# VectorE's set-up moved between the last embedding tiles, and the factors' expansion behind the turn of the normed rows

## The diff under test

`stage2` on TensorE issues the turn of pair p+2 before the factors' expansion of pair p-1 instead of behind it. On VectorE the loop over embedding tiles ends one pair earlier; `mask_queries` comes before the last tile but one and `destinations` before the last tile, the wait for the weights ahead of both. The first pair's normed rows are written `xn` first and `x0` afterwards, behind the last tile's statistics; `stage2(-2)`, which did only these rows on VectorE, falls away.

```diff
@@ -916,10 +916,10 @@
                     turn_factors(p - 1)
                 if live(p + 1):
                     values(p + 1)
+                if live(p + 2):
+                    turn_norm(p + 2)
                 if live(p - 1):
                     expand_factors(p - 1)
-                if live(p + 2):
-                    turn_norm(p + 2)
 
 
             def turn(dst, src, p):
@@ -1157,15 +1157,15 @@
                 dve.tensor_tensor(h[0:TP, t, :], bank[u][0:TP, 0:D], pos[:, :], ALU.add).then_inc(S["h_ready"], 1)
                 dve.wait_ge(S["h_ready"], t + 1)
                 dve.bn_stats(st[:, t, :], h[0:TP, t, :]).then_inc(S["h_stats"], 1)
-            pairs(dve, 0, NPAIR, embedded)
-
-
-            dve.wait_ge(S["norms_ready"], 1)
-            dve.wait_ge(S["weights"], 16 * (len(weights) + len(consts)))
-
             def normed(t):
+                x0_normed(t)
+                xn_normed(t)
+
+            def x0_normed(t):
                 dve.tensor_scalar(x[0:TP, t, 0:D], h[0:TP, t, :], rs[:, MEAN, t:t + 1], rs[:, RSTD, t:t + 1],
                                   ALU.subtract, ALU.mult).then_inc(S["x0_ready"], 1)
+
+            def xn_normed(t):
                 if t >= 2:
                     dve.wait_ge(S["xnT_done"], t // 2)
                 dve.tensor_scalar(xn[t % 2], h[0:TP, t, :], rs[:, MEAN, t:t + 1], rs[:, BOTH, t:t + 1],
@@ -1433,9 +1433,18 @@
                 if has(s, -1):
                     choose_experts(s - 1)
                     choice_kept(s - 1)
+            pairs(dve, 0, NPAIR - 1, embedded)
+            dve.wait_ge(S["weights"], 16 * (len(weights) + len(consts)))
             mask_queries()
+            embedded(NT - 2, 0)
             destinations()
-            for p in range(-2, NPAIR - 1):
+            embedded(NT - 1, 1)
+            dve.wait_ge(S["norms_ready"], 1)
+            for t in range(2):
+                xn_normed(t)
+            for t in range(2):
+                x0_normed(t)
+            for p in range(-1, NPAIR - 1):
                 if 2 * p + 4 <= FIRST < 2 * p + 6:
                     dve.wait_ge(S["norms_ready"], 2)
                 stage2(p)
```

## What the kernel has to compute

```python
h = patches(x) @ W + b;  h = concat([cls_tok, h], axis=1)          # (64, 37, 256)
h = h + attn(layernorm(h));  h = h + moe(layernorm(h))
def attn(x):                                   # 16 heads of 16
    xn = ln(x)*norm1_w + norm1_b
    q, k, v, gate = xn@wq+bq, xn@wk+bk, xn@wv+bv, silu(xn@wg+bg)
    ret = (q k^T / 4 * Dmat) v                 # Dmat: decay per head, causal
    gn = (ret - mean(ret)) / sqrt(var(ret) + eps) * gn_w + gn_b     # per head
    x = x + (gate*gn) @ wo + bo
    u, g = split((ln(x)*norm2_w + norm2_b) @ w_in + b_in)
    return x + (silu(u)*g) @ w_out + b_out
def moe(x):      # 64 experts in 8 groups: the best 4 groups, then the best 6 experts
    return shared_expert(x) + sum(weight_e * expert_e(x))
```

## The kernel as it stood

| | |
|---|---|
| time, median of 3 runs | 768.39 us (767.08 to 769.84) |
| the profiled execution's own time | 768.0 us |
| its span | 766.1 us |
| PE (TensorE matmul) busy | 731.9 us, 96% |
| VectorE, ScalarE, GpSimd busy | 55%, 45%, 46% |
| chain that ended last | PE 81%, DVE 5%, DMA 5%, issue 4% |
| mean granted TensorE clock | 0.982 |

### Profiler output for the unedited kernel

One profiled execution on the slowest core, in us unless ns is written; L12 is line 12 of the kernel. 1 busy time (PEld: TensorE's weight loads), 2 busy tenths in 40 slices (PEclk: granted clock), 3 DMA queues, 4 the chain that ended last, 5 costly groups with the idle time before them and its releaser, 6 DMA issues.

```text
span 766.1 us, 16719 instructions
## 1 busy us (share of the span) xinstructions
PE 731.9 (96%) x5250; PEld 643.0 (84%) x5250; DVE 419.3 (55%) x1527; ACT 345.1 (45%) x862; POOL 349.7 (46%) x397
## 2 busy tenths in 40 slices
PE   5997999999979999999999999999999999999986
PEld 3885888888858888888887889999999999999764
DVE  0334566666554778877755545454444434444487
ACT  0001453535433554454443256666666666666200
POOL 1006521212000177777777536666666656666300
PEclk8999999999989999999988999999999999999999
DMA  5789923232200022222223376677785755564597
GB/s 180 227 278 261 273 78 99 83 96 87 71 1 1 0 89 90 89 89 95 92 101 107 119 227 187 187 228 207 215 267 173 211 158 164 171 175 119 211 418 288
DMA packets 78826, 119.00 MB, mean 155 GB/s; under 512 B 13708, under 2 KB 61845, under 8 KB 78742
## 3 DMA queue, kind: packets, MB, share of 16 engines
q1 hardware_dynamic: 33968, 58.17, 23.4%
q10 hardware_dynamic: 31046, 29.55, 14.0%
q0 software_dynamic: 13728, 30.24, 11.1%
HBM read 126.21 MB, written 54.92 MB: 236 GB/s over the span
## 4 chain that ended last, share of the span: by engine, by line
PE 81%; DVE 5%; DMA 5%; issue 4%; POOL 3%; ACT 1%; SPq 0%; ACTq 0%; DVEq 0%; POOLq 0%
PE bank L775 74%; PE bank L1088 4%; DMA W<-y_tok 3%; POOL y_tok L550 2%; PE bank L930 1%; DMA W<-in_b_tok 1%; PE bank L814 1%; DMA W<-in_cls 1%; DMA y_tok<-W 1%; DVE W L1559 1%; DVE W L1554 0%; DVE W L1552 0%; POOL x_slots L527 0%; DVE W L1556 0%; POOL W L516 0%
## 5 line engine op out<-in xcount | busy, mean ns | idle before, releaser
L775 PE MATMUL bank<-W 128*128 128x128 f32 (+9 forms) x4759 | 707.3, 324 | 21.5 <-DVE W L1157 4.6
L775 PEld LDWEIGHTS bank<-W 128*128 128x128 f32 (+5 forms) x4759 | 602.0, 176 | 104.6 <-issue 23.7
L550 POOL DMA_INDIRECT y_tok<-W x174 | 170.7, 981 | 110.2 <-issue 80.9
L527 POOL DMA_INDIRECT x_slots<-W x114 | 115.3, 1011 | 41.7 <-issue 31.3
L1508 DVE TENSOR_TENSOR W<-bank,W 128x128 f32<-128x128 f32 x174 | 50.7, 292 | 136.0 <-ACT W L738 135.6
L746 ACT ACTIVATE W<-bank,W 128x256 f32<-128x256 f32 x174 | 82.4, 474 | 90.5 <-PE bank L775 68.8
L1088 PE MATMUL bank<-W 128*128 128x128 f32 x348 | 66.7, 273 | 1.2 <-issue 1.2
L732 ACT ACTIVATE W<-bank 128x256 f32<-128x256 f32 x174 | 66.7, 384 | 0.6 <-PE bank L1088 0.6
L1221 DVE TENSOR_TENSOR W<-bank,W 111x444 f32<-111x444 f32 x88 | 48.3, 612 | 11.8 <-PE bank L775 11.8
L664 ACT ACTIVATE W<-bank,W 128x256 f32<-128x256 f32 (+3 forms) x60 | 27.4, 456 | 57.5 <-PE bank L775 56.6
L507 POOL TENSOR_TENSOR W<-W 111x256 f32<-111x256 f32 x22 | 15.8, 718 | 81.9 <-DVE W L1167 81.9
(11 more groups left out here) (155 smaller groups left out, 484.6 us busy)
## 6 DMA issues: line engine op xcount, KB each, us to landing
W<-in_moe SPq DMA_DIRECT2D x174, 384.0 KB
W<-x_slots ACTq DMA_DIRECT2D x166, 137.0 KB, 2.4
W<-y_tok SPq DMA_DIRECT2D x18, 768.0 KB, 10.6
x_slots<-W SPq DMA_DIRECT2D x1, 8768.0 KB, 33.5
W<-in_patches SPq DMA_DIRECT2D x20, 333.0 KB, 5.9
y_tok<-W POOLq DMA_INDIRECT x174
x_rows<-W SPq DMA_DIRECT2D x22, 111.0 KB
h_rows<-W SPq DMA_DIRECT2D x22, 111.0 KB
```

Of the source, the lines that this page charges most:

```text
L527: pool.indirect_dma_start(x_slots, bass.IndirectOffsetOnAxis(ap=slot_i[0:n, t, k:k + 1], axis=0), x[0:n, t, :], None, bounds_check=NE * CA ...
L550: pool.indirect_dma_start(y_tok, bass.IndirectOffsetOnAxis(ap=idx_y[:, b // 2 % EXTRA, b % 2:b % 2 + 1], axis=0), ys[b % YRING], None, bou ...
L775: return pe.matmul(out_, lhsT, rhs, start=start, stop=stop)
```

## On the chip

Run time went down by 0.8%.

| | before | changed |
|---|---|---|
| time, median of 16 runs each | 770.0 us (767.0 to 772.9) | 763.9 us (760.1 to 766.9) |
| ratio, 95% interval | | 0.992 (0.9904 to 0.9937) |
| profiled execution's own time, span | 768.0, 766.1 us | 763.2, 761.4 us |
| PE busy | 731.9 us | 725.8 us |
| mean granted TensorE clock | 0.982 | 0.987 |

The kernel became 6.2 us faster, 4.9 to 7.4 us by the interval (ratio times 770.0). Gains in us are taken from the ratio in this way throughout; the difference of two medians can be a few tenths of a us away from it.

A forecast was written before the change was run, and what follows sets the result against it. The prediction took TensorE's queue and idle stretches to bound the kernel. It took 1.7 us for the start of the heads plus 1.1 us for eight stages, 2.8 us, off 768.4: 765.6 us, range 762.8 to 768.3.

The forecast's parts named there:

- only what shortens TensorE's queue or its idle stretches moves the end: Whole kernel: TensorE is busy 96% of the span and carries 81% of the chain of waits.
- The set-up fits into VectorE's waits: From embedding to heads: masks (0.75 us) and destinations (1.2 us) fit VectorE's 1.58 us waits; turned rows start 1.7 us earlier.
- The rival, that the weights arrive only just before 72 us: At the last embedding tiles: late weights delay the rows about 1.1 us, expansion order gives nothing; 769.5 us, chance slower 0.08.
- Up to a microsecond from TensorE's clock just behind the idle stretch: Behind the idle turn, granted clock 0.71: a shorter gap could give back up to another microsecond, or nothing.
- The expansion's new order, 0.14 us a stage: Eight stages of the heads: values' end to scores' first weight load takes 1.35 us instead of 1.49, 1.1 us in all.
- VectorE has 0.91 us to spare for the later expansion: In the heads' stages: VectorE gets the expanded factors 0.6 us later, with 0.91 us to spare before the scores.

## Afterwards

### Why the prediction had the direction right and the size too small

The kernel became 6.2 us faster (770.0 to 763.9 us; 4.9 to 7.4 us by the interval). The forecast was 2.8 us: 765.6 us within 762.8 to 768.3. The measured 763.9 lies in that range, yet the gain is more than double the forecast one. That it lies there is in part luck: the forecast was counted from 768.4 us, the median of three executions, while over 16 the same kernel takes 770.0; counted from there, the range would have ended at 764.4 us. **The main cause is that TensorE, which is on the path nearly throughout, needs 0.35 us less in each of eight stages of the heads (2.8 us) and starts on the heads 1.7 us earlier, with 0.4 to 1.2 us of half clock saved there besides.**

- **That only what shortens TensorE's queue or its idle stretches moves the end: borne out.** The 2.8 us that eight stages of the heads lose in the traces are found again in the time. With the expansion's order alone the kernel gained 3.5 us (2.1 to 5.0), with the set-up alone 4.5 us (3.1 to 6.1).
- **The set-up fits into VectorE's waits and ScalarE's turned rows come 1.7 us earlier: right.** They came 3.06 us behind the last tile's sum instead of 4.78, 1.72 us. ScalarE's copy of the masks' transposed form ended last, as forecast: with the routing constants alone put back behind the last tile the turn came 1.18 us later, but the turned rows only 0.34.
- **The rival, that the weights arrive only just before 72 us and hold up the masks and both last tiles: it didn't occur.** The masks started directly behind the statistics of the tile before.
- **Up to a microsecond from TensorE's clock just behind the idle stretch, left out of the sum: this belonged in it.** With the old set-up TensorE ran its first projections largely at the lower level of 1.2 GHz, and from the first turned rows to pair 0's values it needed 9.70 to 10.51 us in three profiled kernels; with the new set-up 9.30 and 9.29 us in two. With TensorE's idle time filled by unused matmuls the clock stayed at 2.4 GHz and the stretch took 8.28 us whichever set-up stood before it. So the set-up brings 1.7 us of idle time and 0.4 to 1.2 us of clock, 2.1 to 2.9 in all.
- **The expansion's new order, 0.14 us a stage: this is the step that failed most.** I priced the expansion alone at 1.07 us, the distance from its first weight load to the next group's, and added 0.28 us. That was the price of an expansion between weights of another height: 0.96 us of loads and 0.11 us of idle loader. Directly ahead of the scores it took 0.87 us: 1.82 from its first load to the first one behind the scores, less the 0.95 of the scores alone. The 0.20 us between the two prices are what the sum lacked in each stage. A stage went from 12.76 to 12.41 us: 0.35 us, 2.8 us in eight, instead of 1.1. The loader's idle time before expansion, turn and scores fell from 4.2 to 2.0 us in seven stages, 0.31 us each, most of the 0.35. The values, the turn, and what lies before them load weights 128 or 111 rows high, the expansion and the scores 32 rows; the old order changes height three times, the new one once. With half of the expansion on either side of the turn (three changes again) a stage took 12.74 us. So the gain isn't by the matmul, nor from the earlier turn; nor from a wait for the factors, which ScalarE had copied 1.4 us before the expansion began. That the height of the weights is the reason is read from these idle times; no run changed it alone.

The Trainium skill, page TensorEngine Tiling (Array Packing), section Key Properties, says that changing the tiling mode, not just the tile, drains TensorE. The traces agree in that the loader stands idle 0.34 us between the values and the expansion and not between the expansion and the scores, both of 32 rows, whose 24 loads run as one group of 1.53 us; what it waits for in the 0.34 us no run shows.

- **VectorE has 0.91 us to spare for the later expansion: right.** The expanded factors came 0.38 us later, not 0.6, and its wait before the scores' masks fell from 0.91 to 0.20 us and stayed a wait.

The two mechanisms give 2.1 to 2.9 and 2.8 us, 4.9 to 5.7 together, inside the interval of the time. Beyond that a microsecond or two is missing: the set-up alone gained 3.1 to 6.1 us in the time, above what its trace shows, while both parts together gained less than the sum of each alone. The clock also falls behind the heads and at the end of the routing, and it does so from execution to execution: from the ninth to the last transpose of factors the eight profiled kernels took either 17.5 us (three) or 19.0 to 19.2 us (five), with the old and with the new set-up, and from 390 to 412 us the mean granted clock was 0.77 in six of them and 1.00 in two.

The mean granted clock of every execution says more than one trace of each kernel. It was 0.979 in 25 executions of the kernel before, 0.980 in 7 with the expansion's order alone, 0.984 in 6 with the set-up alone, 0.982 in 16 of the changed kernel, and 0.986 in the 15 of the two filled kernels. Within the executions of one kernel, those with a clock higher by 0.001 were 0.4 to 0.6 us faster. As an estimate, the clock thus brings 0.6 to 0.9 us for the order, 2.0 to 2.9 us for the set-up and 1.1 to 1.6 us for both (from the unrounded means), the half clock at the start included. With the 2.8 us of the stages and the 1.7 us of idle time this makes 3.4 to 3.7, 3.7 to 4.6 and 5.6 to 6.1 us, where 3.5, 4.5 and 6.2 us were measured. So the missing part of the set-up's gain goes with the clock. Why the clock falls less in later parts of the program when TensorE idles less at the start is not shown.

### What to carry to other kernels

Where matmuls with short weights (32 rows) stand between full-height ones in TensorE's queue, put them next to others of their height and, as far as this case shows, count the changes of height, not the matmuls; price an order by the loader's idle time at its borders. Work that a critical engine waits for should be moved into its producer's waits for the stage before, and the helper chain behind it (here transposes and a copy of masks) looked at first, since it and not the data may come last. A gap in TensorE's work costs its own length and then some of the work behind it at half clock, which is to be added to the sum.

### What the runs showed of the hardware

- Between the last embedding matmul and the first queries TensorE stands idle 4.8 us with the old set-up and 2.9 us with the new one, with eight transposes in between. Either way half clock followed: 3.4 us of it in the kernel before and in the changed one (from the granted clock by the microsecond), and 6.8 us in each of two other profiled kernels with the old set-up. Against full clock the projections behind the gap lose 1.4 to 2.2 us with the old set-up and 1.0 us with the new one.
- Eight unused matmuls in that gap of the kernel before paid for themselves, though three of them held up the path by 0.88 us: ratio 0.997 (0.9957 to 0.9984).
- The distance between two stages repeats to 0.02 us within and between executions (12.41 in the three unfilled kernels of the new order, 12.75 to 12.76 in the old), while the whole time scatters by 6 us: a change of 0.3 us a stage is read surely from the trace, and hardly from one time.
